# Reordering the first stage of a two-layer attention kernel: where the context and weight loads are issued, how two weights are laid out, and the instruction order of four engines

### Which function is being tuned?

```python
# B, S, D = 16, 128, 128; 8 experts, F = 512
def _L0_xattn_ref(encoder_hc, decoder_hq, w_sim, b_sim, W_qv, b_qv):
    w1, w2, w3 = (w_sim[:d], w_sim[d:2 * d], w_sim[2 * d:])
    Sim = (encoder_hc @ w1)[:, :, None] + (decoder_hq @ w2)[:, None, :] + jnp.einsum('bid,bjd->bij', encoder_hc * w3, decoder_hq) + b_sim[0]
    A = jax.nn.softmax(Sim, axis=2)
    hq_hat = jnp.einsum('bij,bjd->bid', A, decoder_hq)
    Batt = jax.nn.softmax(jnp.max(Sim, axis=2), axis=1)
    hc_bar = jnp.einsum('bi,bid->bd', Batt, encoder_hc)[:, None, :]
    hc_hat = jnp.broadcast_to(hc_bar, encoder_hc.shape)
    feats = jnp.concatenate([encoder_hc, hq_hat, encoder_hc * hq_hat, encoder_hc * hc_hat], axis=-1)
    return feats @ W_qv + b_qv

def _L0_ffn_ref(x, gate_w1, gate_b1, gate_w2, gate_b2, W1, b1, W2, b2, TW1, Tb1, TW2, Tb2):
    h = jax.nn.relu(jnp.einsum('bsh,oh->bso', x, gate_w1) + gate_b1)
    g = (jnp.einsum('bso,eo->bse', h, gate_w2) + gate_b2).mean(axis=1)
    mW1 = W1 + jnp.einsum('be,efh->bfh', g, TW1)
    mW2 = W2 + jnp.einsum('be,ehf->bhf', g, TW2)
    u = jax.nn.gelu(jnp.einsum('bsh,bfh->bsf', x, mW1) + (b1 + g @ Tb1)[:, None, :])
    return jnp.einsum('bsf,bhf->bsh', u, mW2) + (b2 + g @ Tb2)[:, None, :]
...
x = x + jnp.tanh(g_xattn[0]) * _L0_xattn_ref(_layernorm(x), ctx_1024, ...)
x = x + jnp.tanh(g_ffn[0]) * _L0_ffn_ref(_layernorm(x), ...)
x = x + jnp.tanh(g_xattn[1]) * _L1_xattn_ref(_layernorm(x), ctx_1024, ...)   # 16 heads of 64
x = x + jnp.tanh(g_ffn[1]) * _L1_ffn_ref(_layernorm(x), ...)                 # top-k routed attention
```

### Which lines change?

The four context loads are all issued by ScalarE, and each pair of flows shares one semaphore. W1 is loaded by four transfers instead of eight and W2 by one instead of two, with the rows left in another order over the partitions; `shared` and `chosen_rows` read with another stride to match. GpSimd's `shift_row`, which waits for W_qv, b_qv and the gates, goes ahead of the four `root_in`. The lists of calls of ScalarE, VectorE and TensorE in the first stage are put in another order. The code cut from the diff is context only.

```diff
@@ -257,7 +257,7 @@
...
-        ld_c = [signal(f"ld_c{i}") for i in range(B // GB)]
+        ld_c = [signal(f"ld_c{i}") for i in range(2)]
@@ -334,8 +334,8 @@
...
-            w = w[:, chunk:chunk + FI * R2].rearrange("p (u r i) -> p u r i", u=2, r=R2)
-            return w[:, n % 2, 4 * k:4 * k + 4, :].unsqueeze(2).to_broadcast([P, 4, B, FI // 2])
+            w = w[:, chunk:chunk + FI * R2].rearrange("p (i r) -> p r i", r=R2)
+            return w[:, 4 * k:4 * k + 4, FI // 2 * (n % 2):FI // 2 * (n % 2 + 1)].unsqueeze(2).to_broadcast([P, 4, B, FI // 2])
@@ -380,9 +380,6 @@
...
-            c_in = ctx_1024.rearrange("b s d -> s b d")
-            for w in flows[2:4]:
-                load(c_all[:, w.group, :], c_in[:, w.group, :], ld_c[flows.index(w)])
@@ -390,15 +387,13 @@
...
-                for u, half in enumerate((TOP, LOW)):
-                    load(w1n[half, c, :], W1.rearrange("(u i c r) h -> u c r i h", u=2, c=FC, r=R2)[u, c], ld_l0)
-            for u, half in enumerate((TOP, LOW)):
-                load(w2n[half, :], W2.rearrange("(u i r) f -> u r i f", u=2, r=R2)[u], ld_l0)
+                load(w1n[:, c, :], W1.rearrange("(v c r) h -> c v r h", c=FC, r=R2)[c], ld_l0)
+            load(w2n[:, :], W2, ld_l0)
...
-            sp.wait_ge(ld_l0.sem, 16 * 18)
+            sp.wait_ge(ld_l0.sem, 16 * 13)
@@ -482,7 +477,7 @@
...
-            root_in(0), root_in(1), root_in(2), root_in(3), shift_row(), shifted(0), shifted(1), shifted(2)
+            shift_row(), root_in(0), root_in(1), root_in(2), root_in(3), shifted(0), shifted(1), shifted(2)
@@ -562,8 +557,8 @@
...
-            for w in flows[0:2]:
-                load(c_all[:, w.group, :], c_in[:, w.group, :], ld_c[flows.index(w)])
+            for i, w in enumerate(flows):
+                load(c_all[:, w.group, :], c_in[:, w.group, :], ld_c[i // 2])
@@ -637,14 +632,14 @@
...
-            squared_in(0), squared_in(1), squared_in(2), context_turned(0), squared_in(3), turned_in(0)
-            context_turned(1), context_turned(2), turned_in(1), context_turned(3), turned_in(2), turned_in(3)
-            exp_rows(0), exp_rows(1), exp_rows(2), exp_rows(3), exp_batch(0), weights_turned(0)
-            weights_turned(1), weights_turned(2), exp_batch(1), exp_batch(2), attended(0), attended(1)
-            attended(2), weights_turned(3), exp_batch(3), attended(3), squared_out(0), squared_out(1)
-            squared_out(2), turned_out(0), turned_out(1), gate_weights_turned(), squared_out(3), gate_hidden(0)
-            up_weights_turned(), turned_out(2), down_weights_turned(), gate_hidden(1), turned_out(3)
-            gate_hidden(2), gate_hidden(3)
+            squared_in(0), squared_in(1), squared_in(2), squared_in(3), context_turned(0), turned_in(0)
+            context_turned(1), turned_in(1), context_turned(2), turned_in(2), context_turned(3), turned_in(3)
+            exp_rows(0), exp_rows(1), exp_rows(2), exp_rows(3), weights_turned(0), exp_batch(0), exp_batch(1)
+            weights_turned(1), weights_turned(2), weights_turned(3), attended(0), attended(1), attended(2)
+            exp_batch(2), exp_batch(3), attended(3), squared_out(0), turned_out(0), squared_out(1)
+            gate_weights_turned(), squared_out(2), up_weights_turned(), squared_out(3), gate_hidden(0)
+            turned_out(1), turned_out(2), down_weights_turned(), gate_hidden(1), turned_out(3), gate_hidden(2)
+            gate_hidden(3)
@@ -875,7 +870,7 @@
...
-            chosen_rows = ident[:, :].rearrange("p (u r i) -> p r i u", u=2, r=R2)
+            chosen_rows = ident[:, :].rearrange("p (u i r) -> p r i u", u=2, r=R2)
@@ -983,16 +978,16 @@
...
-            total(0), mean_in(0), total(1), mean_in(1), total(2), variance_in(0), mean_in(2), variance_in(1)
-            total(3), norm_in(0), mean_in(3), norm_in(1), variance_in(2), variance_in(3), weigh(0), norm_in(2)
-            norm_in(3), weigh(1), row_max(0), weigh(2), weigh(3), row_max(1), inverse_sums(0), spread_max(0)
-            row_max(2), row_max(3), spread_max(1), inverse_sums(1), spread_max(2), inverse_sums(2), batch_max(0)
-            batch_max(1), spread_max(3), batch_max(2), mean_product(0), batch_max(3), mean_token(0)
-            inverse_sums(3), mean_weights(0), mean_product(1), mean_product(2), mean_token(1), mean_token(2)
-            mean_weights(1), mean_weights(2), residual(0), mean_product(3), mean_out(0), mean_token(3)
-            residual(1), variance_out(0), mean_out(1), mean_weights(3), residual(2), variance_out(1)
-            norm_out(0), mean_out(2), norm_out(1), residual(3), variance_out(2), mean_out(3), norm_out(2)
-            variance_out(3), norm_out(3)
+            total(0), mean_in(0), total(1), mean_in(1), variance_in(0), total(2), mean_in(2), total(3)
+            variance_in(1), mean_in(3), norm_in(0), variance_in(2), norm_in(1), variance_in(3), norm_in(2)
+            weigh(0), weigh(1), norm_in(3), weigh(2), row_max(0), row_max(1), weigh(3), row_max(2)
+            spread_max(0), inverse_sums(0), row_max(3), spread_max(1), inverse_sums(1), spread_max(2)
+            spread_max(3), batch_max(0), inverse_sums(2), inverse_sums(3), batch_max(1), batch_max(2)
+            mean_product(0), batch_max(3), mean_product(1), mean_token(0), mean_weights(0), mean_token(1)
+            mean_weights(1), mean_product(2), mean_token(2), residual(0), mean_out(0), mean_weights(2)
+            mean_product(3), variance_out(0), mean_token(3), mean_weights(3), norm_out(0), residual(1)
+            residual(2), mean_out(1), mean_out(2), residual(3), variance_out(1), mean_out(3), variance_out(2)
+            norm_out(1), norm_out(2), variance_out(3), norm_out(3)
@@ -1447,7 +1442,7 @@
...
-                pe.wait_ge(ld_c[g].sem, 16)
+                pe.wait_ge(ld_c[g // 2].sem, 32)
@@ -1504,7 +1499,7 @@
...
-                pe.wait_ge(ld_l0.sem, 16 * 18)
+                pe.wait_ge(ld_l0.sem, 16 * 13)
@@ -1523,13 +1518,13 @@
...
-            turn_context(0), turn_in(0), turn_context(1), turn_context(2), turn_in(1), similar(0)
-            turn_context(3), turn_in(2), turn_in(3), row_part(0), similar(1), similar(2), similar(3)
-            row_part(1), row_part(2), spread_max(0), spread_max(1), row_part(3), spread_max(2), turn_weights(0)
-            turn_weights(1), turn_weights(2), spread_max(3), attend(0), attend(1), attend(2), turn_weights(3)
-            project(0), attend(3), project(1), project(2), project(3), turn_out(0), turn_out(1)
-            turn_gate_weights(), gate_hidden(0), gate_hidden(1), turn_up_weights(), turn_out(2)
-            turn_down_weights(), gate_hidden(2), turn_out(3), gate_hidden(3)
+            turn_context(0), turn_context(1), turn_context(2), turn_context(3), turn_in(0), turn_in(1)
+            row_part(0), turn_in(2), similar(0), similar(1), turn_in(3), similar(2), row_part(1), similar(3)
+            row_part(2), row_part(3), turn_weights(0), spread_max(0), spread_max(1), spread_max(2)
+            spread_max(3), attend(0), turn_weights(1), turn_weights(2), turn_weights(3), attend(1), attend(2)
+            attend(3), project(0), project(1), project(2), project(3), turn_out(0), turn_gate_weights()
+            turn_up_weights(), gate_hidden(0), turn_out(1), turn_out(2), turn_down_weights(), gate_hidden(1)
+            gate_hidden(2), turn_out(3), gate_hidden(3)
```

### Where does the old version spend its time?

How to read it: one execution, slowest core, us unless ns; L and a number is a source line. 1 busy time by engine, 2 the same in 40 slices (tenths; PEclk the granted TensorE clock), 3 DMA queues, 4 the chain that set the end, 5 groups by cost and what they waited for, 6 DMA issues and landing times.

```text
span 691.1 us, 18144 instructions
## 1 busy us (share of the span) xinstructions
PE 634.1 (92%) x6335; PEld 493.3 (71%) x6335; DVE 587.3 (85%) x1813; ACT 540.4 (78%) x1914; POOL 185.8 (27%) x214
## 2 busy tenths in 40 slices
PE   3886999976798999999999999999999999999977
PEld 2874888754575777676777777776767777777746
DVE  5894767795789999999999999999999999989673
ACT  5557366476488988988888989889888989898845
POOL 3441028302121322224041313222240413131211
PEclk9899999997799999999999999999999999999999
DMA  6653052000000000000000000000000000000000
GB/s 158 156 124 112 2 161 84 1 2 1 1 2 1 3 5 0 4 0 3 4 0 4 0 4 0 4 0 4 4 0 4 0 4 0 4 0 5 5 1 9
DMA packets 13637, 15.11 MB, mean 22 GB/s; under 512 B 2178, under 2 KB 10779, under 8 KB 13348
## 3 DMA queue, kind: packets, MB, share of 16 engines
q1 hardware_dynamic: 11716, 14.16, 7.8%
q10 hardware_dynamic: 1888, 0.53, 0.3%
HBM read 13.64 MB, written 1.05 MB: 21 GB/s over the span
## 4 chain that ended last, share of the span: by engine, by line
PE 77%; DVE 8%; ACT 6%; issue 5%; DMA 1%; POOL 1%; ACTq 0%; POOLq 0%; DVEq 0%
PE bank L1830 8%; PE bank L1798 7%; PE bank L1787 6%; PE bank L1661 5%; PE bank L1662 5%; PE bank L1663 5%; PE bank L1714 5%; PE bank L1816 5%; PE bank L1728 4%; PE bank L1735 4%; PE bank L1721 4%; PE bank L1697 2%; PE bank L1748 2%; PE bank L1564 2%; PE bank L1707 2%
## 5 line engine op out<-in xcount | busy, mean ns | idle before, releaser
L516 POOL TENSOR_TENSOR merge_region<-merge_region,late_region 128x512 f32<-128x512 f32 x64 | 71.7, 1120 | 106.4 <-DVE late_region L1236 106.4
L716 ACT ACTIVATE merge_region<-bank,late_region 128x128 f32<-128x128 f32 x256 | 89.8, 391 | 0.1
L765 ACT ACTIVATE early_region<-bank,late_region 128x64 f32<-128x64 f32 x256 | 76.5, 336 | 0.1
L531 POOL TENSOR_TENSOR early_region<-early_region,late_region 128x512 f32<-128x512 f32 x32 | 34.4, 1076 | 148.9 <-DVE late_region L1345 148.9
L1830 PEld LDWEIGHTS bank<-expert_region,early_region 128*128 128x128 f32 x512 | 62.9, 192 | 4.7 <-ACT early_region L783 0.9
L1830 PE MATMUL bank<-expert_region,early_region 128*128 128x128 f32 x512 | 64.0, 275 | 0.4 <-ACT early_region L783 0.4
L1798 PE MATMUL bank<-expert_region,w1n 128*128 128x512 f32 x128 | 63.8, 603 | 0.0
L449 POOL TENSOR_TENSOR late_region<-late_region,minus_half 128x1 f32<-128x1 f32 (+1 forms) x40 | 26.2, 654 | 135.5 <-DVE late_region L1169 117.6
L716 ACT ACTIVATION_READ_ACCUMULATOR merge_region<-bank,late_region 128x1 f32 x256 | 59.3, 232 | 0.0
L765 ACT ACTIVATION_READ_ACCUMULATOR early_region<-bank,late_region 128x1 f32 x256 | 58.9, 230 | 0.0
L1721 PEld LDWEIGHTS bank<-ident,merge_region 128*128 128x128 f32 x256 | 32.2, 143 | 31.4 <-issue 24.2
(11 more groups left out here) (326 smaller groups left out, 1884.3 us busy)
## 6 DMA issues: line engine op xcount, KB each, us to landing
expert_region<-in_L_ffn_TW SPq DMA_DIRECT2D x4, 1024.0 KB
x_all<-in_x SPq DMA_DIRECT2D x4, 256.0 KB, 6.3
expert_region<-in_L_ffn_w_out SPq DMA_DIRECT2D x1, 1024.0 KB, 15.2
out_x<-w1n SPq DMA_DIRECT2D x16, 64.0 KB, 1.5
early_region<-in_ctx SPq DMA_DIRECT2D x2, 256.0 KB, 10.3
early_region<-in_ctx ACTq DMA_DIRECT2D x2, 256.0 KB, 9.5
wq<-in_L_xattn_Wq SPq DMA_DIRECT2D x1, 512.0 KB
wk<-in_L_xattn_Wk SPq DMA_DIRECT2D x1, 512.0 KB
```

What stands on the lines that cost most here:

```text
L516: nc.gpsimd.tensor_tensor(part, part, rinv[:, 4 * j:4 * j + 4].unsqueeze(2).to_broadcast([P, 4, S]), ALU.mult).then_inc(t["x_pn"].sem, 1)
L716: ins = nc.scalar.activation(Pm[:, 4 * j + h, :], bank[S_BANK[j]][:, h * S:(h + 1) * S], ACT.Exp, bias=nmx[:, 4 * j + h:4 * j + h + 1], ac ...
L765: ins = nc.scalar.activation(P2[:, g, at], bank[T_BANK[g]][:, at], ACT.Exp, bias=nm2[:, g, h:h + 1], accum_out=den[:, g, h:h + 1])
```

### How fast was the old version?

| | |
|---|---|
| measured time | 694.49 us (693.13 to 695.56) |
| profiled execution, its own time | 693.13 us |
| its span | 691.1 us |
| TensorE / VectorE / ScalarE / GpSimd busy | 92% / 85% / 78% / 27% |
| first stage, start to barrier | 0 to 67.0 us |
| mix stage | 69.25 to 92.3 us |
| context loads of ScalarE's queue | issued from 3.02 us, first context transpose on TensorE at 11.95 us |
| context loads of SyncE's queue | issued from 2.96 to 5.49 us |
| W_qv load | issued at 7.42 us, 8.2 us to landing |
| W1 loads | eight, issued from 11.40 us, 5.21 us of issuing |
| W2 loads | two, 1.22 us of issuing |
| first expert weight load issued | 21.12 us |
| load of bo issued | 26.16 to 60.65 us (the issue is held for 34.49 us) |
| last piece of ScalarE on the chain before the barrier | 64.13 to 65.80 us |

### Faster or slower?

Change in run time: +0.74%.

The changed kernel takes 701.2 us (median of 5 runs, 699.24 to 701.94) against 694.89 us before (5 runs); the ratio is 1.0074, with a 95% interval of 1.0051 to 1.0097. It is slower by 0.5 to 1.0%. Measured a second time, later, against the kernel before, it gave 1.0073 (1.0049 to 1.0096).

The account below looks back on a forecast made before the run. The prediction took VectorE as nearest its limit in the first stage, busy 34.9 of 40 us; a 1 to 2.5 us charge against a 2 to 3.5 us credit netted near -0.7 us, so 694.5 - 0.7 gave 693.8 us, range 690.8 to 697.0 us.

Parts of the forecast that it names:

- That step: Mix stage: the strided read of the shared weight costs nothing; a strided-write copy took 602 ns, the add 682 ns.
- 1 to 2.5 us of added idle time of VectorE: First stage, up to the first row maximum: charge for the first norm moving from 11.65 to about 14.5 us.
- the credit of 2 to 3.5 us: First stage: row maxima come closer together and VectorE's last mean no longer waits behind a 1.1 us norm; gains 2 to 3.5 us.
- The start of the stage got later: First stage: shift row first makes roots wait for W_qv, landing near 13 us; first norm near 14.5 us.
- SyncE did not bind: End of first stage: with fewer issues before the expert weights, SyncE arrives 3 to 4 us earlier at the barrier.
- The strongest way to the other side: First stage: bunched flows make engines idle in turn, barrier 3 us later, 697.5 us; slower by over 0.3% had chance 0.21.

### Why was the prediction wrong?

The forecast was 693.8 us, a gain of 0.7 us; the kernel took 701.2 us, 6.3 us more than before (0.74%). Two parts of the change cost time: the new layout of W1 and W2, and GpSimd's shift_row put ahead of its inverse roots. The others together give nothing that could be measured.

**The main cause: the new weight layout, which VectorE reads with a stride.** With the old layout and all else of the change the kernel took 1.0025 of before (1.0002 to 1.0048) instead of 1.0074 (1.0051 to 1.0097); and with shift_row behind the roots again it took 1.0057 with the new layout and 1.0004 with the old one. So in the changed lists the layout costs 0.5% of time. The intervals of the first pair do not overlap; those of the second (1.0031 to 1.0083, 0.9975 to 1.0034) only just touch.

The forecast held that reading the shared weight with a stride of 8 float32 elements costs VectorE nothing, because another copy that writes with a stride took 602 ns for 512 elements, less than the add's 682 ns. That step failed. The add took 1,075 ns instead of 682 ns. Sixteen adds make 16 x 0.393 = 6.3 us, against the 5.0 us that VectorE idled behind TensorE in that stage, so VectorE became the limit from 81 to 94 us. That 6.3 us is also the measured loss is chance: the stage, from its first matmul to the gelu table load, took 25.6 to 26.4 us in the four profiled kernels with the slow add, and 24.1 to 24.7 us in the seven without, before among them: 1.6 us more on average.

The comparison behind that step was itself unfit: it set a copy against an add, and not against a copy without the stride. The trace of the kernel before has two such copies of 512 elements, which write them one behind the other:

```profile
L1128 DVE COPY wkr<-wrT 128x512 f32<-128x512 f32 x1 | 0.4, 421 | 0.0
L1033 DVE COPY attn_region<-p_small 128x512 f32<-128x512 f32 x1 | 0.4, 419 | 0.0
```

Against their 419 and 421 ns the copy with the strided write, 602 ns, was already a slow one. The two read each of four values 128 times over where it reads runs of 16 elements, so how much of the difference is the stride's is not shown.

With every strided access of the new layout taken away, the new loads left in and shift_row behind the roots, the adds were back at 681 ns, the stage at 24.5 us, and the kernel took 1.0026 of before instead of 1.0057. That puts some 0.3% on the strides, which fits the 1.6 us of the traces, but the intervals of the two overlap (1.0031 to 1.0083, 1.0001 to 1.0051), so the timed runs alone do not show this share. Whether the other 0.2% is in the new loads is open: the interval of 1.0004 with the old layout (0.9975 to 1.0034) overlaps that of 1.0026. Of the layout on its own, in the old lists, the timed runs show no loss (1.0008, 0.9978 to 1.0038), though its profile has the same slow adds and a mix stage of 26.4 us.

The Trainium skill, page "Advanced Engine Details and Errata", section "Memory Cachelines", says that SBUF is served in lines of 16 bytes and that an access pattern that touches another line with every element pays a penalty. The add agrees: at 32 bytes from element to element it takes 1.58 times as long. The copy that the forecast leaned on points the same way: VectorE wrote it at 128 bytes from element to element and took 602 ns, against 419 and 421 ns for the two copies above.

**The second cause: shift_row ahead of the roots.** The forecast saw that every root would wait for W_qv, and priced it as 1 to 2.5 us of added idle time of VectorE up to the first row maximum, which the new lists would win back. The size was wrong. W_qv landed 11.0 us after its issue and not 8.2 us, so the first norm started at 16.8 us instead of the 14.5 us forecast, and the first row maximum came at 25.95 us instead of 21.89 us. shift_row ahead of the roots in the kernel before, with nothing else changed, cost 0.35% (1.0009 to 1.0062). Taken out of the changed lists it gave back about 0.2% (1.0025 to 1.0004 with the old layout, 1.0074 or 1.0073 to 1.0057 with the new one), which agrees but is not clear of the noise of either pair. In the old lists the barrier came 1.6 us later in its one profile.

**The lists: no gain was found for the credit of 2 to 3.5 us.** With the context loads on ScalarE and the new lists, and neither the layout nor shift_row first, the barrier comes at 67.2 us instead of 67.0 us and the kernel takes 1.0004 of before (0.9975 to 1.0034). In the changed kernel VectorE is busy 34.7 us of the 40 us from 20 us on, against 34.9 us before. Its idle time there comes from waits for the other engines, and a new order of the same calls moved it without removing it. The lists were not run alone, so a small gain that the later contexts use up is not excluded.

**What held.** The start of the stage got later, as forecast. ScalarE's issue of four context loads held it 5.67 us, and its first square slipped from 7.28 to 9.95 us, which the forecast had not seen. While shift_row holds the roots this costs nothing: with the context loads split again the barrier was at 70.2 us against 70.0 us. SyncE did not bind: it was done at 62.6 us, 2.3 us earlier than before and 8 us ahead of the barrier; the forecast had 3 to 4 us. The strongest way to the other side that the forecast named, 697.5 us, was late contexts and roots that are not made up, with the barrier 3 us later. Its first half came true: the barrier was 4.0 and 2.2 us later in the two profiles, through the roots. But it left out the layout, the larger part of the loss.

**Where the rest of the 6.3 us lies is open.** The span of the first profile of the changed kernel is 9.0 us over before, that of the second 2.8 us; the timed runs say 6.3 us. The first has TensorE at its lower speed until about 27 us: 16 score matmuls take 3.43 us, where the second has them in 2.06 us and its barrier 1.8 us earlier. The Trainium skill, page "TensorE: Matmul & The Clock Gate", section "What's actually happening", says that the slow state (1.2 GHz) is the default and activity releases it; the trace agrees in that all kernels begin with slow transposes, 8 in 1.94 us in the changed one.

A second difference lies far behind the change, where layer 1 begins. The same stretch of work before, then in the first profile after (the columns are us, TensorE, its weight loads, VectorE, ScalarE, GpSimd, granted clock, DMA share, GB/s):

```profile
157.70:180.20 22.50, 19.07 (x195) 14.37 (x196) 10.80 (x32) 14.87 (x48) 5.08 (x6) 0.84 0.00 1
164.50:188.60 24.10, 21.25 (x194) 16.00 (x195) 10.77 (x31) 15.06 (x48) 5.09 (x6) 0.73 0.00 1
```

It took 1.6 us longer at a lower granted clock. From the gelu table load to the end, the seven profiled kernels without the slow add took 597.7 to 598.2 us. The four with it took 599.9 and 600.5 us in two profiles (executions of 701.82 and 700.61 us) and 596.9 us in the other two (695.77 and 695.58 us, each the shortest of its kernel). Of the changed kernel 12 of 13 executions took over 698.5 us, and with shift_row put back 10 of 12, against 1 of 12 without the strides. So part of what the timed runs charge to the layout may be time that TensorE's clock costs behind the mix stage; no run tested that.

### What carries over to other kernels?

Price a change of layout at every place that reads or writes it, by comparing two durations of the same operation on the same engine, one with the stride and one without; a strided copy against an unstrided add says nothing. Then compare the sum with the idle time that the rows show for that engine in that stage. When a small operation that waits for a large load is moved ahead of the work that feeds the next engine, the load's landing becomes the start of the stage. And with profiles of one kernel that differ by 6 us, in part through TensorE's clock, let timed kernels with single parts undone say what a part costs, and the trace say why.

### What did the runs show of the hardware?

- A stride of 8 float32 elements (32 bytes) costs three kinds of access time: VectorE's add from PSUM and SBUF 1,075 instead of 682 ns (512 elements), its sum over ident 578 instead of 398 ns (256 elements), ScalarE's write of 512 elements 1,057 to 1,107 instead of 573 to 610 ns. A copy of VectorE that writes 512 elements with a stride of 32 elements took 602 ns, two that write them one behind the other 419 and 421 ns.
- TensorE makes up a permutation on the way: turned against an identity with permuted columns, w1T and w2T came out in another order, and ScalarE copied them in 576 and 611 ns, as before.
- In the first stage TensorE's matmuls reached their full speed near 21 us in some profiles and near 27 us in others, the same kernel among both; from there on everything is up to 2.5 us later. The granted clock column reads 1.00 in the window of 20 to 30 us in either profile of that kernel: there only the matmuls' durations show it.
- Work of VectorE that falls together with an operation of GpSimd can take about 1 us more. In the second profile of the changed kernel, four norms of one flow took 2.06 us, and those of the flow before, with no GpSimd work on x beside them, 1.11 us.
